# Two GNN layers with routed and dense expert layers on one core: identity products in TensorE's pauses, five norm chains instead of six, first values split on VectorE, eleven results sent inside the loop, dense biases by one product, dense layers later

## The chip, the core and the metric

One core of a Trainium2 chip runs the whole program. Its engines are TensorE (PE, with its weight loads as PEld), VectorE (DVE), ScalarE (ACT), GpSimd (POOL) and SyncE (SP, which only issues DMAs here). Each engine works through its own list in order; they meet at semaphores. The metric is device time in microseconds, median of the runs.

## The reference

Four residual layers follow each other on `x` (4096 rows of 128 numbers); each is fed the layer norm of `x`.

```python
x = x + gnn0(layernorm(x), adj)      # masked softmax attention over 4096 nodes
x = x + ffn0(layernorm(x))           # two of eight experts, chosen once from the mean row
x = x + gnn1(layernorm(x), adj)      # weights exp(e[j]) over neighbours j, e from a tanh projection
x = x + ffn1(layernorm(x))           # two of eight experts per row
# inside ffn0
out = layer_norm(mixture + x) * gamma + beta
# inside gnn1
e = tanh(input @ W + b) @ a
att = mask * exp(e - max) / sum
return att @ (input @ W)
# inside ffn1
mask = one_hot(top_k(x @ Wg + bg, 2)).sum(-2)
y = gelu(x @ W1 + b1) @ W2 + b2      # for each expert
out = sum over experts of mask * y
```

## The kernel before

The rows lie in 32 tiles of 128 rows, 4 tiles (`SUB`) to a group, 8 groups (`GROUPS`). All orders are written out by hand, engine by engine; no planner sets them. Four functions follow each other.

`prepare` and `attend` compute the first layer, up to 444 us in the profile. They call `first_root` and `last_root` but are otherwise untouched.

`mix_and_project` (444 to 540 us) has three parts. First the two experts are chosen and their weights split in high and low halves; TensorE turns groups 0 and 1 meanwhile. Then, group by group, TensorE runs `up` (12 products of 512 columns) and `down` (16 of 128 columns), ScalarE the GELUs, VectorE `add_outputs`, which also measures means and variances. Last come the norms: `scale(n, ...)` turns measured statistics of one or two pairs of groups into a reciprocal root by a chain of 15 small dependent VectorE operations (`row_statistics`, `inverse_root`). The norm of the mixture is applied by ScalarE (`normalize_outputs`), multiplied by gamma on POOL (`scale_outputs`) and added by VectorE (`add_rows`, which measures the sum for the next norm). The norm of that sum is applied by ScalarE (`normalize_sums`) for groups 0 to 5 and by VectorE for 6 and 7; `BY_ACT` is 6. `CHAINS` says how many pairs each of the six chains covers. For each pair i of groups TensorE runs `turn_again(i)` (turns), `score(i - 1)` (16 products of 2 columns) and `project(i)` (2 products of 512 columns); ScalarE copies (`keep_turned`) and takes the tanh (`keep_projection`). At the end VectorE and POOL find the largest e.

`gather_and_route` starts with a loop over levels (one here). VectorE makes weighted values, ScalarE their high half in float16 (`keep_high`), VectorE the low half (`keep_low`), piece by piece (`PIECES`); TensorE multiplies them with the kept mask, 64 products for each of 8 groups (`gather_chunk`). Between these products finished groups are normalised, gated and scattered by POOL to an HBM buffer sorted by expert (`dispatch`). The first 13 (`FIRST`) tiles of 256 sorted rows go through their expert inside the loop, at fixed hooks. POOL sends finished tiles to a second HBM buffer by indirect DMAs, two for each tile (`results`); the first `SENT` tiles are sent in the loop. SP leaves the loop when all scatters and those sends have landed and the other engines have reported, and only then loads the rows of tiles 17 to 34 (`load_rows`).

After the loop the remaining tiles k = 13 to 34 follow: `turn_rows(k + 2)`, `up(k + 1)`, `down(k)` on TensorE, GELU on ScalarE, weights, tokens and outputs on VectorE. The last group of rows is not routed: every expert is computed for it densely, `dense_up(e)` and `dense_down(e)`, and `dense_add(e)` on VectorE adds it where the row chose it (`picked`). Some of these stand between tiles (`DENSE_UP`, `DENSE_DOWN`), the rest after them. When all sends have landed, SP loads the second buffer back in seven loads; VectorE adds two results for each row, with `ADDS_BEFORE` dense adds ahead of certain groups, and SP stores the groups. The last dense add of expert 7 releases the last store.

Of the kernel before, what the change touches and what calls it, by code (L numbers as in the profile page):

```python
# [13 lines left out]
I32 = mybir.dt.int32  # L14
# [32 lines left out]
SENT = 9  # L47
# [39 lines left out]
def first_root(nc, ch, y, v, t0):  # L87


    ch.link(nc.vector.tensor_scalar(y.bitcast(I32), v.bitcast(I32), -0.5, float(0x5F3759DF - 0x40000000), ALU.mult, ALU.add))  # L90
    ch.link(nc.vector.tensor_tensor(t0, y, y, ALU.mult))
    ch.link(nc.vector.tensor_tensor(t0, v, t0, ALU.mult))
    ch.link(nc.vector.scalar_tensor_tensor(out=y, in0=t0, scalar=3.0, in1=y, op0=ALU.add, op1=ALU.mult))


def last_root(nc, ch, y, v, t0, scale=1.0):


    a, s = 0.5 * 1.000875, 0.375 * 0.5 * 1.000875 * scale
    r = math.sqrt(s)  # L100
    ch.link(nc.vector.scalar_tensor_tensor(out=t0, in0=y, scalar=-a * a * r, in1=y, op0=ALU.mult, op1=ALU.mult))
    ch.link(nc.vector.tensor_tensor(t0, v, t0, ALU.mult))
    ch.link(nc.vector.scalar_tensor_tensor(out=t0, in0=t0, scalar=-10.0 / 3.0 * r, in1=t0, op0=ALU.add, op1=ALU.mult))
    ch.link(nc.vector.scalar_tensor_tensor(out=y, in0=t0, scalar=5.0 * s, in1=y, op0=ALU.add, op1=ALU.mult))


def inverse_root(nc, ch, y, v, t0, scale=1.0):

    first_root(nc, ch, y, v, t0)
    last_root(nc, ch, y, v, t0, scale)  # L110
# [553 lines left out]
def mix_and_project(nc, io, sb, ps):  # L664

    with ExitStack() as ctx:
# [38 lines left out]
        CHAINS = (1, 2, 2, 1, 1, 1)  # L705
# [53 lines left out]
        with nc.Block() as block:  # L759
# [19 lines left out]
            def _(pool):  # L779
# [40 lines left out]
                for i in range(2, GROUPS // 2):  # L820
                    scale_outputs(i)
# [4 lines left out]
            def _(dve):  # L826
# [81 lines left out]

                def add_rows(i):
# [7 lines left out]
                def scale(n, outputs, sums):  # L917
# [7 lines left out]
                    inverse_root(nc, pc, y, v, s0)  # L925
# [25 lines left out]
                dve.wait_ge(norm_ready, 6)  # L951
# [51 lines left out]
            def _(act):  # L1003
# [60 lines left out]
                def normalize_sums(i, chains):  # L1064
                    for g in (2 * i, 2 * i + 1):
                        normalize_again(x1, g, chains, X_ROWS[i]).then_inc(xn2_act, 1)

                def keep_turned(i):
                    for g in (2 * i, 2 * i + 1):
# [89 lines left out]

# [993 lines left out]
```

## Time and profile before

| | |
|---|---|
| median of 3 runs | 803.83 us (803.75 to 805.1) |
| the profiled execution | 803.43 us |
| its span, first to last instruction | 801.7 us |
| mean granted clock of TensorE | 0.964 of full speed |
| busy: PE / DVE / ACT / POOL | 717.6 / 557.3 / 510.4 / 183.6 us |

The profiled execution's own time stands beside its span; the difference of 1.7 us lies around the first and the last instruction. A busy TensorE may run at one of two clocks, so its busy time is to be read with the granted clock of the same stretch.

### The profile page before, as it was taken

The numbers are of one execution on the slowest core, as the hardware profiler recorded it, in microseconds if no ns is written. First come the engines' busy times: TensorE is split into PE (matmuls) and PEld (weight loads), VectorE is DVE, ScalarE is ACT, GpSimd is POOL, SyncE is SP. The second block draws the span as 40 slices with busy tenths as digits, with TensorE's granted clock in tenths as the row PEclk, the third lists the DMA queues.
The fourth block names the chain that finished last, engine by engine and source line by source line (L and its number), as shares of the span: only waits on it lengthen the run. The fifth ranks groups of instructions, "written<-read, shape, count | busy, mean of one in ns | idle before, by whom it ended". The sixth has DMA issues, their size and how long they took to land. (4 is left out here: it accounts for less than half of the span.)

```text
span 801.7 us, 11503 instructions
## 1 busy us (share of the span) xinstructions
PE 717.6 (90%) x3481; PEld 419.3 (52%) x3481; DVE 557.3 (70%) x1617; ACT 510.4 (64%) x776; POOL 183.6 (23%) x224
## 2 busy tenths in 40 slices
PE   1857999999999999999996599779999999979984
PEld 1643444444444444444443499654555566667863
DVE  7785668777787887878787637855667555555538
ACT  1835888888888888888885677853233434524331
POOL 2350000000000000000000255300344465567750
PEclk9978999999999999999999599988999999999998
DMA  5208999999997898878881400004011321243126
GB/s 138 78 1 246 297 282 251 297 245 289 280 263 227 252 244 230 255 222 267 234 246 45 146 1 1 1 1 131 22 35 42 82 74 39 66 111 101 38 68 234
DMA packets 97934, 121.91 MB, mean 152 GB/s; under 512 B 8511, under 2 KB 76356, under 8 KB 97617
## 3 DMA queue, kind: packets, MB, share of 16 engines
q1 hardware_dynamic: 93840, 113.72, 50.6%
q0 software_dynamic: 4032, 7.47, 2.8%
q8 instruction: 27, 0.44, 0.2%
q14 instruction: 35, 0.28, 0.1%
HBM read 87.47 MB, written 34.60 MB: 152 GB/s over the span
## 5 line engine op out<-in xcount | busy, mean ns | idle before, releaser
L562 DVE SCALAR_TENSOR_TENSOR probs<-adj,probs 128x1024 f32<-128x1024 int32 x128 | 156.7, 1224 | 83.1 <-ACT probs L535 79.3
L485 PE MATMUL ps<-x,qT 128*128 128x512 f16 x768 | 189.1, 383 | 3.4 <-PEq L212 3.4
L535 ACT ACTIVATE probs<-ps 128x1024 f32<-128x1024 f32 x128 | 131.1, 1024 | 52.0 <-PE ps L485 52.0
L546 ACT ACTIVATE mask<-probs 128x1024 fp8e4<-128x1024 f32 x128 | 134.0, 1047 | 0.0
L497 PE MATMUL ps<-probs,v 128*128 128x512 f32 x256 | 130.7, 592 | 0.0
L485 PEld LDWEIGHTS ps<-x,qT 128*128 128x128 f16 x768 | 75.8, 99 | 95.8 <-issue 7.3
L1468 PE MATMUL ps<-mask,parts 128*128 128x512 fp8e4 x512 | 118.8, 383 | 6.6 <-DVE parts L1839 6.6
L568 DVE TENSOR_TENSOR p_lo<-probs,p_hi 128x512 f16<-128x512 f32 x128 | 87.5, 684 | 0.1
L782 POOL MEMSET hT<- 128x128 f32 x1 | 0.2, 205 | 379.2 <-POOLq L438 379.2
L543 ACT ACTIVATE p_hi<-probs 128x512 f16<-128x512 f32 x128 | 79.6, 622 | 1.9 <-DVE probs L562 1.9
L1468 PEld LDWEIGHTS ps<-mask,parts 128*128 128x128 f16 x512 | 49.7, 99 | 59.2 <-DVE parts L1839 8.3
L1799 POOL DMA_INDIRECT mixed_spill<-mask x70 | 69.2, 989 | 39.4 <-issue 26.6
L1777 POOL DMA_INDIRECT sorted_rows_spill<-rows,slots x56 | 54.9, 981 | 70.1 <-issue 45.9
L497 PEld LDWEIGHTS ps<-probs,v 128*128 128x128 f32 x256 | 48.1, 190 | 17.3
L1670 ACT ACTIVATE mask<-ps,mask 128x256 f32<-128x256 f32 x70 | 29.3, 473 | 37.3 <-PE ps L1525 36.0
L502 PE MATMUL ps<-p_lo,v 128*128 128x512 f16 x128 | 48.5, 379 | 2.8 <-DVE p_lo L568 2.8
L499 PE MATMUL ps<-p_hi,v 128*128 128x512 f16 x128 | 48.5, 379 | 0.0
L500 PE MATMUL ps<-p_hi,v 128*128 128x512 f16 x128 | 48.5, 379 | 0.0
L1525 PE MATMUL ps<-mask 128*128 128x256 f32 x140 | 37.4, 389 | 4.4 <-DVE mask L1968 3.1
L1973 DVE TENSOR_TENSOR mask<-ps,mask 128x256 f32<-128x256 f32 x35 | 14.7, 421 | 36.8 <-PE ps L1536 36.6
L1536 PEld LDWEIGHTS ps<-mask 128*128 128x128 f32 x280 | 36.5, 191 | 2.6 <-ACT mask L1670 0.8
L1536 PE MATMUL ps<-mask 128*128 128x128 f32 x280 | 36.9, 275 | 0.6 <-DVE mask L1973 0.6
(309 smaller groups left out, 1008.4 us busy)
## 6 DMA issues: line engine op xcount, KB each, us to landing
adj<-in_adj SPq DMA_DIRECT2D x128, 512.0 KB, 5.2
sorted_rows_spill<-blank SPq DMA_DIRECT2D x32, 528.0 KB
sorted_rows_spill<-blank SPq DMA_DIRECT2D x14, 330.0 KB
mask<-sorted_rows_spill SPq DMA_DIRECT2D x35, 132.0 KB, 2.4
mask<-mixed_spill SPq DMA_DIRECT2D x7, 512.0 KB, 7.3
mask<-in_x SPq DMA_DIRECT2D x4, 512.0 KB, 6.2
feat_spill<-mask SPq DMA_DIRECT2D x8, 256.0 KB, 2.0
x_feat<-in_x SPq DMA_DIRECT2D x8, 256.0 KB, 4.7
```

What stands on the lines that cost most here:

```text
L485: ins = nc.tensor.matmul(out, qT[:, q_half, j], kT[:, c, k_half * GROUP:(k_half + 1) * GROUP], start=(n == 0), stop=(n == 2))
L497: nc.tensor.matmul(out, v32[:, jp, :], probs[:, k % RING, 0:GROUP], start=(jp == 0), stop=False)
L499: nc.tensor.matmul(out, v16[:, jp, 1, :], p_hi[:, u, :], start=False, stop=False)
L535: nc.scalar.activation(probs[:, k % RING, :], ps[:, b:b + 2, :].rearrange("p b n -> p (b n)"), ACT.Exp, scale=1.0 / QK_SCALE ** 2).then_in ...
L543: nc.scalar.activation(p_hi[:, k % SLOTS, :], probs[:, k % RING, GROUP:], ACT.Copy).then_inc(hi_ready, 1)
L546: nc.scalar.activation(mask[:, k * W:(k + 1) * W], probs[:, k % RING, :], ACT.Sign, saturate=False).then_inc(mask_kept, 1)
L562: nc.vector.scalar_tensor_tensor(out=probs[:, k % RING, :], in0=adj[:, k % LOADS, :], scalar=0.0, in1=probs[:, k % RING, :], op0=ALU.is_gt ...
L568: nc.vector.tensor_tensor(p_lo[:, k % SLOTS, :], probs[:, k % RING, GROUP:], p_hi[:, k % SLOTS, :], ALU.subtract)\
L1468: ins = nc.tensor.matmul(sums_bank(c, part), parts[:, t, part, :], mask[:, (c * TILES + t) * GROUP:(c * TILES + t + 1) * GROUP], start=(t ...
L1536: ins = nc.tensor.matmul(down_out[:, h * D:(h + 1) * D], hT[:, k % SLOTS, f, h * P:(h + 1) * P], current[:, k % WEIGHTS, F + f * D:F + (f ...
L1777: nc.gpsimd.indirect_dma_start(out=io["sorted"][:, :], out_offset=bass.IndirectOffsetOnAxis(ap=slots[:, n, t:t + 1].bitcast(U32), axis=0), ...
L1799: nc.gpsimd.indirect_dma_start(out=io["mixed"][:, :], out_offset=bass.IndirectOffsetOnAxis(ap=sorted_rows[:, k, h, D:D + 1].bitcast(U32), ...
```

## The change

1. `keep_awake`: products of the identity matrix with itself, written to PSUM columns that nobody reads. 3 after `turn(0)`, 10 after `turn(1)`, 9 among the last projections, 12 after `score(3)`, 10 on entry of the level loop, 10 after the loop's last tile, 6 before `up(13)`.
2. Norms: five chains, (1, 2, 2, 2, 1) pairs. The mixture's last pair and the third pair of sums share chain 3. The last pair is centred and multiplied by gamma on VectorE beside that chain's links (`scale_centred`), scaled and added by `add_scaled`. ScalarE's `normalize_outputs(3)`, POOL's `scale_outputs(3)` and VectorE's `add_rows(3)` are gone. `add_rows(2)` stands ahead of chain 3.
3. Order of projections: `score(1)` ahead of `turn_again(2)`, `score(2)` ahead of `turn_again(3)` on TensorE; `keep_projection(1)` ahead of `normalize_sums(2)` on ScalarE.
4. Gather: the first piece has two tiles, and VectorE makes its high half.
5. `SENT` 11: two more tiles are sent in the loop, behind the last `dispatch`.
6. Dense layers: the choices are turned (k = 19) and multiplied with the biases of the eight experts (8 rows by 128) by four products (k = 20); VectorE adds them once (k = 21). SP loads these biases ahead of the row loads. `dense_add` has no bias add and reads PSUM directly; `dense_down` waits for `dense_read` of the add two experts before. Between tiles there are two ups (k = 25, 33) and one down (k = 29), where there were four ups (22, 26, 30, 34) and three downs (24, 28, 32). Four dense adds stand ahead of group sum 0, where there were two.

```diff
-SENT = 9
+SENT = 11
-    ch.link(nc.vector.tensor_tensor(t0, y, y, ALU.mult))
+    ch.mark(nc.vector.tensor_tensor(t0, y, y, ALU.mult))
+    beside(1)
+    ch.wait()
...
-        CHAINS = (1, 2, 2, 1, 1, 1)
+        CHAINS = (1, 2, 2, 2, 1)
...
-                for i in range(2, GROUPS // 2):
-                    scale_outputs(i)
+                scale_outputs(2)
...
+                def scale_centred(s):
+                    r = Z_ROWS[3] * PAIR + s
+                    t = 3 * PAIR + s
+                    ch.mark(nc.vector.scalar_tensor_tensor(out=xn[:, t, :], in0=xn[:, t, :], scalar=mean2[:, r:r + 1], in1=gamma[:, :],
+                                                           op0=ALU.subtract, op1=ALU.mult))
+                def add_scaled(g):
+                    ch.wait()
+                    dve.wait_ge(norm_ready, 4)
+                    dve.wait_ge(beta_added, g + 1)
+                    for s in range(SUB):
+                        t, r = g * SUB + s, Z_ROWS[3] * PAIR + g % 2 * SUB + s
+                        ins = nc.vector.scalar_tensor_tensor(out=x1[:, t, :], in0=xn[:, t, :], scalar=rstd2[:, r:r + 1], in1=x1[:, t, :],
+                                                             op0=ALU.mult, op1=ALU.add)
+                    ins.then_inc(x2_ready, 1)
+                    dve.wait_ge(x2_ready, g + 1)
+                    measure(x1, g, X_ROWS[3]).then_inc(x2_measured, 1)
...
-                scale(3, 4, 2)
                 add_rows(2)
-                scale(4, 4, 3)
-                add_rows(3)
-                scale(5, 4, 4)
+                scale(3, 4, 3, beside=scale_centred)
+                add_scaled(6)
+                add_scaled(7)
+                scale(4, 4, 4)
...
                 normalize_sums(1, 3)
-                normalize_outputs(3, 4)
                 keep_projection(0)
                 keep_turned(1)
-                normalize_sums(2, 5)
                 keep_projection(1)
+                normalize_sums(2, 4)
...
+                def keep_awake(bank, times):
+                    for _ in range(times):
+                        nc.tensor.matmul(ps[:, bank, P:2 * P], sb["ident"][:, :], sb["ident"][:, :], start=True, stop=True)
                 turn(0)
+                keep_awake(DOWN_BANK, 3)
                 turn(1)
+                keep_awake(DOWN_BANK, 10)
...
-                for i in range(GROUPS // 2):
-                    turn_again(i)
-                    if i:
-                        score(i - 1)
-                    project(i)
-                score(GROUPS // 2 - 1)
+                turn_again(0)
+                project(0)
+                turn_again(1)
+                score(0)
+                project(1)
+                score(1)
+                keep_awake(GATE_BANK, 3)
+                turn_again(2, 4)
+                project(2)
+                keep_awake(GATE_BANK, 2)
+                score(2)
+                turn_again(3)
+                project(3)
+                score(3)
+                keep_awake(COLUMN_BANK, 12)
...
-        PIECES = [(0, 1), (1, 2), (2, 4)] + [(t, t + SUB) for t in range(SUB, TILES, SUB)]
+        PIECES = [(0, 2), (2, 4)] + [(t, t + SUB) for t in range(SUB, TILES, SUB)]
...
-        DENSE_UP = {FIRST + 9 + 4 * e: e for e in range(4)}
-        DENSE_DOWN = {FIRST + 11 + 4 * e: e for e in range(3)}
-        ADDS_BEFORE = {0: 2, 2: 1, 4: 1}
+        BIAS_AT = FIRST + 6
+        DENSE_UP = {FIRST + 12: 0, FIRST + 20: 1}
+        DENSE_DOWN = {FIRST + 16: 0}
+        ADDS_BEFORE = {0: 4, 2: 1, 4: 1}
...
+                sp.dma_start(expert_bias, io["b2b"]).then_inc(weights_in, 16)
                 for k in range(LOADED, ROUTED_STEPS):
                     load_rows(k, rows_in[1][(k - LOADED) % LOADS], (k - LOADED) // LOADS)
...
+                    if k == BIAS_AT:
+                        pe.wait_ge(last_chosen, 1)
+                        for n in range(SUB):
+                            ins = nc.tensor.transpose(ps[0:E, SMALL_BANK, n * P:(n + 1) * P], picked[:, n, :], sb["ident"][:, :])
+                        ins.then_inc(dense_turned, 1)
+                    if k == BIAS_AT + 1:
+                        pe.wait_ge(weights_in, 96)
+                        pe.wait_ge(dense_x_ready, 2)
+                        for n in range(SUB):
+                            ins = nc.tensor.matmul(ps[:, TURN_BANK, n * P:(n + 1) * P], pickedT[:, n * P:(n + 1) * P], expert_bias, start=True, stop=True)
+                        ins.then_inc(dense_turned, 1)
...
-                    for i in range(len(PIECES)):
+                    for i in range(1, len(PIECES)):
                         keep_high(i)
...
                     dispatch(level, LAST - 1)
+                    for k in range(9, SENT):
+                        results(k)
...
                     make_values(0)
+                    dve.wait_ge(values_ready, 1)
+                    ch.mark(nc.vector.tensor_scalar(parts[:, 0:PIECES[0][1], 0, :], values[:, 0, 0:PIECES[0][1], :], 1.0 / PART_SCALE, None, ALU.mult))
...
-                    bias = weights[:, e_, 2 * F:2 * F + D].unsqueeze(1).to_broadcast([P, SUB, D])
-                    nc.vector.tensor_tensor(dense_y[:, :, :], ps[:, 4 + e_ % 2, :].rearrange("p (s d) -> p s d", d=D), bias, ALU.add).then_inc(dense_read, 1)
...
+                    if k == BIAS_AT + 2:
+                        dve.wait_ge(dense_turned, 3)
+                        last.link(nc.vector.tensor_tensor(group_of(x_tiles, LAST), group_of(x_tiles, LAST), ps[:, TURN_BANK, :], ALU.add))
+                        dve.sem_inc(dense_read, 1)
```

## Rows read from the trace of the kernel before

**Rows 1.** Stretches: length, busy us of PE, PEld, DVE, ACT, POOL, PE clock, DMA.
```profile
453.70:457.60 3.90, 3.82 (x9) 3.04 (x10) 3.28 (x11) 2.94 (x6) 0.88 (x1) 0.50 0.10 21
...
519.00:525.90 6.90, 6.90 (x22) 4.73 (x22) 6.15 (x32) 5.36 (x13) 0.00 (x0) 0.51 0.00 1
...
542.50:546.30 3.80, 3.74 (x9) 1.07 (x10) 3.66 (x8) 1.68 (x3) 0.00 (x0) 0.50 1.09 343
...
740.00:770.00 30.00, 30.00 (x203) 26.08 (x201) 15.17 (x38) 11.49 (x27) 22.36 (x24) 1.00 0.12 36
```

**Rows 2.** Timeline, start of the mixture: start us, duration us, engine, line, idle before.
```profile
448.90 1.11 PE L1132 MATMUL ps<-ident,xn 128*128 128x128 f32 x4 [1.55 <-ACT xn L1011]
...
453.78 0.79 PE L1144 MATMUL ps<-xT_hi,w_pair_lo 128*128 128x512 f32 x1 [3.77 <-DVE w_pair_lo L882]
```

**Rows 3.** Timeline, norms and projections, 511 to 536 us.
```profile
511.05 0.83 DVE L79 TENSOR_TENSOR w_all<-w_all 128x8 f32<-128x8 f32 x1
...
514.25 0.69 DVE L913 TENSOR_TENSOR x<-xn,x 128x512 f32<-128x512 f32 x1
...
517.82 1.18 DVE L82 SCALAR_TENSOR_TENSOR w_all<-w_all 128x8 f32<-128x8 f32 x1
...
518.26 2.87 PE L1206 MATMUL ps<-w_all 128*128 128x2 f32 x16 [3.00 <-ACT w_all L1082]
...
521.00 0.69 DVE L913 TENSOR_TENSOR x<-xn,x 128x512 f32<-128x512 f32 x1
...
532.16 1.96 PE L1199 MATMUL ps<-w_all 128*128 128x512 f32 x4
...
534.04 1.95 PE L1206 MATMUL ps<-w_all 128*128 128x2 f32 x16
```

**Rows 4.** Groups by line, VectorE, 511 to 529 us: busy us, mean ns.
```profile
L898 DVE BATCH_NORM_STATS2 w_all<-x 128x6 f32<-128x128 f32 x16 | 3.5, 281 | 0.1
...
L955 DVE TENSOR_SCALAR xn<-x,w_all 128x128 f32<-128x128 f32 x8 | 2.1, 338 | 0.0
```

**Rows 5.** Timeline, start of the gather.
```profile
542.53 0.42 DVE L1833 TENSOR_TENSOR values<-xn,weight 128x256 f32<-128x256 f32 x1
...
542.56 7.66 PE L1468 MATMUL ps<-mask,parts 128*128 128x512 fp8e4 x26 [6.57 <-DVE parts L1839]
```

**Rows 6.** Timeline, TensorE, last routed product and dense products.
```profile
770.85 1.13 PE L1536 MATMUL ps<-mask 128*128 128x128 f32 x8 [0.61 <-DVE mask L1973]
...
778.72 1.88 PE L1546 MATMUL ps<-mask,weights 128*128 128x512 f32 x4
...
780.44 1.95 PE L1557 MATMUL ps<-weights,mask 128*128 128x128 f32 x16
...
782.22 1.88 PE L1546 MATMUL ps<-mask,weights 128*128 128x512 f32 x4
```

**Rows 7.** The chain that ended last, end of the span: start us, us, what.
```profile
782.42 0.70 DVE mask L2046
...
784.29 0.61 DVE mask L2084
...
797.77 1.14 DVE x L2050 x4
```

**Rows 8.** Timeline, POOL, first and last of 52 sends after the loop.
```profile
707.84 0.97 POOL L1799 DMA_INDIRECT mixed_spill<-mask  x1 [3.11 <-DVE mask L1973]
...
775.39 0.97 POOL L1799 DMA_INDIRECT mixed_spill<-mask  x1 [0.30 <-issue]
```

**Rows 9.** SP, TensorE behind tile 17, and DMA issues with us to landing.
```profile
708.55 20.42 SPq L1405 DMA_DIRECT2D mask<-sorted_rows_spill  x18
...
716.20 1.13 PE L1525 MATMUL ps<-mask 128*128 128x256 f32 x4 [0.78 <-DVE mask L1968]
...
mask<-sorted_rows_spill SPq DMA_DIRECT2D x18, 132.0 KB, 2.6
...
mixed_spill<-mask POOLq DMA_INDIRECT x52, 2.6
```

More of the change, by code:

```diff
@@ L96, in last_root, with first_root @@
-def last_root(nc, ch, y, v, t0, scale=1.0):
+def first_root(nc, ch, y, v, t0, beside=lambda n: None):
+    ch.mark(nc.vector.tensor_scalar(y.bitcast(I32), v.bitcast(I32), -0.5, float(0x5F3759DF - 0x40000000), ALU.mult, ALU.add))
+    beside(0)
+    ch.wait()
+    ch.mark(nc.vector.tensor_tensor(t0, y, y, ALU.mult))
+    beside(1)
+    ch.wait()
+    ch.mark(nc.vector.tensor_tensor(t0, v, t0, ALU.mult))
+    beside(2)
+    ch.wait()
+    ch.mark(nc.vector.scalar_tensor_tensor(out=y, in0=t0, scalar=3.0, in1=y, op0=ALU.add, op1=ALU.mult))
+    beside(3)
+    ch.wait()
@@ L99, in last_root @@
+def last_root(nc, ch, y, v, t0, scale=1.0, beside=lambda n: None):
     a, s = 0.5 * 1.000875, 0.375 * 0.5 * 1.000875 * scale
     r = math.sqrt(s)
[L101 to L104, printed above, removed]
@@ L107, in inverse_root @@
-def inverse_root(nc, ch, y, v, t0, scale=1.0):
-    first_root(nc, ch, y, v, t0)
-    last_root(nc, ch, y, v, t0, scale)
+    ch.mark(nc.vector.scalar_tensor_tensor(out=t0, in0=y, scalar=-a * a * r, in1=y, op0=ALU.mult, op1=ALU.mult))
+    beside(4)
+    ch.wait()
+    ch.mark(nc.vector.tensor_tensor(t0, v, t0, ALU.mult))
+    beside(5)
+    ch.wait()
+    ch.mark(nc.vector.scalar_tensor_tensor(out=t0, in0=t0, scalar=-10.0 / 3.0 * r, in1=t0, op0=ALU.add, op1=ALU.mult))
+    beside(6)
+    ch.wait()
@@ L113, in tiles_of, with inverse_root @@
+    ch.mark(nc.vector.scalar_tensor_tensor(out=y, in0=t0, scalar=5.0 * s, in1=y, op0=ALU.add, op1=ALU.mult))
+    beside(7)
+    ch.wait()
+def inverse_root(nc, ch, y, v, t0, scale=1.0, beside=lambda n: None):
+    first_root(nc, ch, y, v, t0, beside)
+    last_root(nc, ch, y, v, t0, scale, beside)
 def tiles_of(ap):
@@ L915, in add_rows, with scale @@
                         measure(x1, g, X_ROWS[i]).then_inc(x2_measured, 1)
-                def scale(n, outputs, sums):
+                def scale(n, outputs, sums, beside=lambda n: None):
                     dve.wait_ge(z_measured, 2 * outputs)
@@ L1453, in _, with keep_awake @@
                 first_tiles = [first_ for first_, _ in PIECES]
+                def keep_awake(times):
+                    for _ in range(times):
+                        nc.tensor.matmul(up_out[:, 0:P], sb["ident"][:, :], sb["ident"][:, :], start=True, stop=True)
                 def gather_chunk(c, between):
@@ L1611, in _ @@
                 turn_rows(FIRST + 1)
+                keep_awake(6)
                 up(FIRST)
@@ L1813, in level_of @@
                     dispatch(level, LAST - 2)
-                    for k in range(5, SENT):
+                    for k in range(5, 9):
                         results(k)
                     dispatch(level, LAST - 1)
+                    for k in range(9, SENT):
+                        results(k)
                     pool.wait_ge(y_ready[0], FIRST)
```

42 lines of the change are left out of this document (23 added, 19 removed).

## The prediction

> **What bounds the kernel now.** I read the granted clock by stretch first [rows 1], then the timeline of the four engines around each place the diff touches, then VectorE's groups of that stretch, last the chain that ended last. Up to 444 us nothing changes. After that TensorE does nearly all the work, but not always at its full clock: 0.50, the lower of its two levels (1.2 of 2.4 GHz), while the first up-products of the mixture run, 0.51 over 519 to 525.9 us, 0.50 over the first 3.8 us of the gather [rows 1]; all three follow a pause, of 3.77 and 3.0 us in the first two [rows 2, 3]. Reader, see also that from 740 to 770 us TensorE is busy 30.00 of 30.00 us: there whatever is taken from TensorE shortens the stage. The end belongs to VectorE: from 782.4 us on it goes without a rest through group sums and dense adds, and the last store leaves after 798.9 us [rows 7].
>
> **A, start of the mixture.** Added: 3 and 10 identity products in pauses in which TensorE waits for ScalarE and for the low weights. One costs about 0.27 us at the low clock (four turns of the same size take 1.11), ten 2.7 us, in the pause of 3.77 us [rows 2], so nothing is pushed. If they raise the clock, the 9 products that took 3.82 us [rows 1] take half: at most 1.9 us. Less reaches the end, because the first activation follows after a table load and the second group's products wait for it. Bounds 0 and 1.9; taken 0.5, nearer to nothing, since whether such products raise the clock no row shows.
>
> **B, norms and projections.** VectorE's row now: a chain from 511.05, two adds with measuring from 514.25, a chain (with 517.82 inside), two adds from 521.00, a last chain, eight scalings [rows 3, 4]. Chain 3 thus costs 3.2 us. An add_rows costs 3.1 us (two adds of 0.69 [rows 3], eight measurings, of 16 that took 3.5 [rows 4]); twice that. The fourth chain lasts from 517.45 to 521.00, 3.55, of which 1.0 is one operation stretched to 1.18 us; the first also holds one of 0.83 [rows 3]. With 2.65 for the last chain and 2.1 for the scalings that is 17.7 us. After: add_rows(2) 3.1; one chain of double width 2.7 with eight more operations beside its links; two times add_scaled, four operations of about 0.28 and four measurings, 2.1 each; a chain 2.65; scalings 2.1. The eight beside: their price has no row. Below it is 0 (all in link pauses), above 8 times 338 ns, 2.7 [rows 4]. A chain of 15 operations takes 2.65, some 0.18 us a link, and eight scalings follow each other every 0.27 [rows 4]; I take 0.27 and another 0.1 for the link's own operation in place of 0.2: 0.17 each, 1.4 in all, half-way between the ends. Sum 16.1, a gain of 1.6; POOL's remaining product may still stretch one operation (0.5), so I count 1.1.
>
> The Trainium skill, "VectorE: DVE Perf Modes", section "The DRAIN you can't avoid", says that the next operation does not start until the pipe of the one before is empty, so work beside a link would be hidden nowhere. In this trace eight scalings of 338 ns mean take 2.1 us, not 2.7 [rows 4], so they do overlap; by the rule the sum would be 1.3 us worse.
>
> ScalarE loses eight normalisations and POOL two products; both stood ahead of what TensorE waits for. keep_projection(1) now stands ahead of normalize_sums(2), which waits for it, but chain 3 ends only about 1 us before that. On TensorE score(1) goes ahead of turn_again(2) and score(2) ahead of turn_again(3). Today, between the last scaling (529.0) and the end of the stage (536.0), a score of 1.9 comes first, then project(3) from 532.16 and score(3) 534.04 + 1.95 [rows 3]. After: turn 0.5 and its latency 0.2, copy 0.7, half of project(3) 1.0, tanh 0.8, half of score(3) 1.0, with waits 5.1 against 7.0: 1.9 more. TensorE's own work from score(0) on is four scores of 1.9, three projections of 1.96, turns and 9 identity products of 0.11 to 0.27: 16.6 us at full clock, just fitting from 515.3 to 532. Today score(0) takes 2.87 [rows 3] and the stretch 519 to 525.9 is at half clock. B: 1.1 + 1.9 = 3.0 (bounds 0 and 4).
>
> **C, start of the gather.** The low clock holds from 542.5 to 546.3 with 9 products; the first 26 take 7.66 us [rows 1, 5]. VectorE now makes the first two tiles' high parts itself: values of two tiles 0.42 [rows 5], the split between 0.2 and 0.42, next values 0.42, low part 0.42. Today's first values began at 540.8, so the first parts stand at about 542.5 as today, but two tiles at once, and without ScalarE. At full clock a product takes 0.22 us (17 of the 26 in the 3.9 us after 546.3); VectorE delivers four tiles in 1.4 us where TensorE then needs 1.75, so TensorE has 26 done at about 548.9 instead of 550.2: 1.3 us (bounds 0.2, if the clock stays low, and 1.9). The 12 products after score(3) and 10 on entry lie under VectorE's 6.4 us of end-work and cost nothing; at half clock 10 would take 2.7 and push by 0.5.
>
> **D, the tail.** Times as in today's trace. POOL idles 3.11 us up to 707.84 [rows 8]; with SENT = 11 it sends tiles 9 and 10 from 705.0 on, four sends of 1.28 to 710.2, and is 2.8 us ahead; its sends, 52 to 775.39 + 0.97 today [rows 8], end near 772.5. That is not what the end waits for: the loads of mixed rows start 777.59 and VectorE reaches them only at 784.3 [rows 7]. Price: SP leaves the loop only when send 22 has landed, 708.9 + 2.6 = 711.5; then the closing (between 0.7, which its 708.55 today lies behind POOL's 707.84, and 2.5; taken 1.7), 0.4 for the new load of 8 biases ahead of the row loads, and 2.6 until tile 17's rows are there, 716.2 [rows 8, 9]. TensorE has turned tile 17 by 715.4, and everything behind the turn in its order would wait; but the product after it starts only at 716.20, after 0.78 of waiting for VectorE [rows 9]. So 0.3 us, bounds 0 and 2.
>
> TensorE between 707 and the last routed product loses two dense downs (1.78 each: 780.44 to 782.22) and one dense up (1.72: 778.72 to 780.44) [rows 6]; the up at the last tile stood behind that product: 5.3. Added: four turns of the choices (0.5, behind last_chosen, which stands 1 us earlier; tile 20's product waits for VectorE anyway, so 0.1), four bias products (0.45 by the 0.11 of a 128x128 product, bounds 0.4 and 1.1). Without dense work between them tiles cost 2.1 instead of 2.05, 0.2 in all. ScalarE's copy of the turned choices (0.6) and VectorE's one bias add (0.69) lie in stretches where both wait for TensorE. The last routed product ends 771.98 [rows 6] less 5.3 plus 0.1, 0.5, 0.2, 0.3: 767.8. From there up(2) waits 0.5 for its activation and four experts take 3.5 each (778.72 to 782.22 [rows 6]): the fourth down ends 782.3, dense_add(4), now 1.3 instead of 1.78 because the bias add of 0.7 is gone, at 783.6. Then seven group sums of 1.32 and three dense adds of 1.3: 13.2, against 784.2 to 798.9 today, 14.7 [rows 7]. VectorE ends 796.8 instead of 798.9; 2.1, rounded down to 1.8 for TensorE's waits on dense_read (a down now waits for the add two experts before).
>
> **Sum.** 0.5 + 3.0 + 1.3 + 1.8 = 6.6. The profiled execution took 803.43 for its span of 801.7, 0.4 under the median of 803.83. 803.43 less 6.6 is 796.8; 797.2 beside the median. A change of 0.2% (1.6 us) is about what a measurement of this kernel can tell.
>
> **Rivals.**
> 1. The identity products don't move the clock. For it: no row shows such products in a pause. Against: the clock fell after a pause of 3.0 us [rows 3], and the new order leaves none longer than 1 us in that stretch. Then A is 0, C 0.2, B about 1.5 (order and chain remain, part of the stretch is slow): gain 3.5, 800.3.
> 2. The routed stage does not shorten, because rows come late or because activation and product follow each other tile by tile. Then seven downs stand behind the last tile: 771.98 + 14.5 + 1.3 + 13.2 = 801.0 instead of 798.9; D is a loss of 2.1, the total 2.7, 801.1. It decides where the last routed product ends less than 2.1 us earlier than today. Against it: 30.00 of 30.00 busy [rows 1].
> 3. Both: 804.2, no change.
> 4. The operations beside the chain are hidden nowhere: eight whole ones of 338 ns, VectorE's row 1.3 longer, 798.5. The DRAIN rule of the Trainium skill's page cited above would have it so.
> 5. Slower: in the new order TensorE does many small products between waits, the clock falls at the first score and stays low through the projections. The 16.6 us then are 27.6 by what low clock costs (a score 2.87 in place of 1.95 [rows 3], a projection 3.4, four turns 1.1), the stage ends 7 us later than today, the gather gains nothing: 5.6 net of D's 1.8 and a little, 809.4. It is slower than before from about 19 us of low clock in that stretch; today there are 6.9.
>
> **How the numbers follow.** Chances: the sum 0.50 (795.2 to 799.0), rival 4 0.07, rival 1 0.18, rival 2 0.13, rival 3 0.07, rival 5 0.05. Faster 0.88, same 0.07, slower 0.05. The range 794.5 to 801.5 holds the sum with its bounds, rivals 4 and 1 and most of 2; rivals 3 and 5 and the edges are left out.
>
> **What would show it.** A: clock 1.00 before 457 us. B: no stretch of 0.50 between the first score and the gather; eight STT between the chain's links; score(3) ends near 532. C: first 26 gather products in about 6.4 us. D: POOL without a pause at 705; row loads near 714 in today's times; last routed product near 768; group sums starting at about the same place, the end 2 us nearer. Wrong would be, above all, a low clock in the projections or a last routed product that doesn't move.

## The result

The changed kernel takes 801.14 us (median of 5, 799.72 to 802.63), the kernel before 803.83 (803.54 to 805.11): ratio 0.9955, 95% interval [0.9941, 0.9968]. It is faster by 0.45%, 2.7 us, where 6.6 were forecast: a small difference, but its interval lies clear of 1. The profiled execution of it took 802.50 for a span of 800.8, 0.93 less than the profiled one of before; the rest of the 2.7 lies in the other executions (802.50 to the median 1.36, before's profiled to its median 0.40). They differ in the granted clock: its mean is 0.971 in the two slowest of the five and 0.975 to 0.980 in the other three. Where in the program that arises, only profiles can show.

To see where the time went, I read five marks in each trace: (1) TensorE's gate products behind the mixture, (2) VectorE's copy of the scores, (3) the turn of the first sums, behind the gather's first 72 products, (4) the first turn behind the loop, (5) VectorE's last additions. In the timeline of the kernel before (start us, duration us):

```profile
509.22 0.29 PE L1176 MATMUL ps<-wg,w_all 128*128 128x8 f32 x2
...
536.03 0.23 DVE L977 COPY w_all<-ps 128x64 f32<-128x64 f32 x1 [3.98 <-PE ps L1206]
...
559.98 1.07 PE L1481 MATMUL ps<-w_turn,sumsT 128*128 128x129 f32 x8
...
707.28 0.65 PE L1515 MATMUL ps<-ident,mask 128*128 128x128 f32 x4 [2.13 <-DVE mask L1973]
```

And in that of the changed kernel:

```profile
508.16 0.29 PE L1216 MATMUL ps<-wg,w_all 128*128 128x8 f32 x2
...
534.70 0.23 DVE L1011 COPY w_all<-ps 128x64 f32<-128x64 f32 x1 [4.30 <-PE ps L1248]
...
559.20 1.07 PE L1539 MATMUL ps<-w_turn,sumsT 128*128 128x129 f32 x8
...
706.48 0.65 PE L1573 MATMUL ps<-ident,mask 128*128 128x128 f32 x4
...
796.85 1.12 DVE L2126 SCALAR_TENSOR_TENSOR x<-ps,mask,x 128x128 f32<-128x128 f32 x4
```

The last mark before is 797.77 + 1.14 [rows 7]; the mixture's first up-product starts at 453.78 [rows 2] and 453.52. So the changes by stretch, in us gained, are 0.26 up to the first up-product, 0.80 from it to mark 1 (55.44 to 54.64), 0.27 from 1 to 2 (26.81 to 26.54), -0.55 from 2 to 3 (23.95 to 24.50), 0.02 from 3 to 4, 0.14 from 4 to 5 (91.63 to 91.49): 0.94 in all. The 0.26 can't be told from chance: in the profiles of the runs below the first up-product starts between 452.68 and 455.74, since the first layer, in which all of them do the same, ends with up to 3 us of difference.

The changed kernel by stretches, columns as in [rows 1]:

```profile
453.70:457.60 3.90, 3.90 (x20) 3.16 (x21) 3.33 (x9) 3.62 (x7) 1.16 (x1) 1.00 0.11 22
...
516.00:519.40 3.40, 3.40 (x6) 1.29 (x6) 3.28 (x17) 0.69 (x1) 0.00 (x0) 0.51 0.00 0
519.50:529.60 10.10, 9.75 (x72) 8.23 (x71) 7.70 (x35) 6.21 (x13) 0.00 (x0) 1.00 0.01 2
529.70:533.00 3.30, 3.30 (x7) 1.41 (x6) 0.70 (x9) 0.89 (x2) 0.00 (x0) 0.50 0.00 0
533.10:537.40 4.30, 4.30 (x38) 4.16 (x38) 1.91 (x13) 2.10 (x4) 0.38 (x1) 1.00 0.00 0
540.00:543.30 3.30, 3.30 (x18) 3.30 (x17) 3.22 (x7) 2.16 (x4) 0.05 (x1) 0.50 0.99 308
543.60:547.40 3.80, 3.80 (x20) 1.78 (x20) 3.69 (x7) 1.89 (x3) 0.00 (x0) 1.00 1.18 309
```

The mixture now starts at 1.00, where 0.50 stood [rows 1]. In the projections the clock is low twice, 3.4 and 3.3 us, instead of once 6.9. The gather's first products run at 1.00, but look at what lies ahead of them in the timeline:

```profile
534.52 2.92 PE L1196 MATMUL ps<-ident 128*128 128x128 f32 x24
539.72 4.10 PE L1511 MATMUL ps<-ident 128*128 128x128 f32 x20 [2.27 <-issue]
...
540.49 0.42 DVE L1914 SCALAR_TENSOR_TENSOR parts<-parts,values 128x256 f16<-128x256 f16 x1
...
543.65 6.64 PE L1526 MATMUL ps<-mask,parts 128*128 128x512 fp8e4 x30
```

The first low parts are there at 540.49 + 0.42, 1.6 us earlier than before, of which 1.3 are the earlier mark 2. TensorE is then in the ten identity products on entering the loop (20 records, two to a product). They began after a pause of 2.27 us, at the low clock, took 4.10, and the gather starts 2.7 us behind its data. Before, it started at 542.56 [rows 5]: the parts come earlier now, the products later.

The tail, in the changed kernel's timeline:

```profile
713.23 16.95 SPq L1458 DMA_DIRECT2D mask<-sorted_rows_spill  x15
...
715.60 0.44 PE L1573 MATMUL ps<-ident,mask 128*128 128x128 f32 x2 [1.13 <-DMA mask<-sorted_rows_spill]
...
732.45 1.15 PE L1697 MATMUL ps<-mask 8*128 8x128 f32 x8
...
738.63 1.13 PE L1583 MATMUL ps<-mask 128*128 128x256 f32 x4 [0.56 <-DVE mask L2043]
...
762.13 1.13 PE L1583 MATMUL ps<-mask 128*128 128x256 f32 x4 [0.98 <-DVE mask L2043]
...
767.83 1.05 PE L1594 MATMUL ps<-mask 128*128 128x128 f32 x8
...
775.28 3.36 SPq L1493 DMA_DIRECT2D mask<-mixed_spill  x7
...
785.00 0.69 DVE L2163 TENSOR_TENSOR mask<-mask 128x512 f32<-128x512 f32 x1
```

The last routed product ends 62.4 us behind mark 4, before 64.7 ([rows 6], 771.98 less 707.28). VectorE's first sum starts 78.5 behind it, before 76.9 (784.21). From there to the end VectorE needs 13.0 instead of 14.7.

### The profile page after: what moved, and what is told of

Read it like the earlier page. It is cut to its first block and busy times, and to the rows that moved or that the text cites. A ratio compares the mean times of both kernels' runs of the same rounds, so it can differ in the third digit from the quotient of the medians.

```text
span 800.8 us, 11757 instructions
## 1 busy us (share of the span) xinstructions
PE 732.7 (92%) x3613; PEld 435.2 (54%) x3613; DVE 552.4 (69%) x1608; ACT 507.3 (63%) x767; POOL 181.7 (23%) x222
## 5 line engine op out<-in xcount | busy, mean ns | idle before, releaser
L1526 PE MATMUL ps<-mask,parts 128*128 128x512 fp8e4 x512 | 116.9, 379 | 0.0
```

What stands on the lines that cost most here:

```text
L1526: ins = nc.tensor.matmul(sums_bank(c, part), parts[:, t, part, :], mask[:, (c * TILES + t) * GROUP:(c * TILES + t + 1) * GROUP], start=(t ...
```

## The experiments

All are measured beside the kernel before on the same chip; its median there lay between 803.83 and 805.16, so runs are compared by their ratios. "Opening" is the stretch from mark 2 to 3, "projections" from 1 to 2, "tail" from 4 to 5, each in the run's own trace.

| run | median (range) us | ratio to before | projections | opening | tail |
|---|---|---|---|---|---|
| before | | | 26.81 | 23.95 | 91.63 |
| changed kernel | 801.14 (799.72 to 802.63) | 0.9955 [0.9941, 0.9968] | 26.54 | 24.50 | 91.49 |
| no_entry | 802.43 (798.96 to 803.66) | 0.9962 [0.9946, 0.9978] | 24.73 | 23.70 | 91.46 |
| bridge | 801.02 (799.54 to 803.17) | 0.9948 [0.9932, 0.9965] | 28.02 | 23.48 | 91.48 |
| no_products | 807.54 (802.40 to 813.36) | 1.0033 [1.0006, 1.0061] | 24.36 | 23.25 | 93.48 |
| sums_early | 800.69 (798.07 to 801.58) | 0.9949 [0.9935, 0.9964] | 23.34 | 24.50 | 90.19 |
| dense_back | 800.42 (797.59 to 801.96) | 0.9945 [0.9926, 0.9963] | 24.94 | 24.45 | 90.69 |
| sent9 | 801.57 (799.81 to 803.06) | 0.9962 [0.9949, 0.9974] | 25.02 | 24.36 | 91.59 |
| no_tail_products | 802.72 (799.63 to 804.95) | 0.9977 [0.9962, 0.9993] | 23.35 | 24.52 | 93.80 |
| start_and_sums | 799.60 (795.19 to 803.38) | 0.9929 [0.9904, 0.9953] | 29.57 | 22.47 | 89.25 |
| all_three | 800.34 (795.27 to 803.82) | 0.9934 [0.9913, 0.9955] | 29.58 | 22.48 | 89.39 |
| fill_pauses | 797.23 (794.83 to 799.72) | 0.9914 [0.9892, 0.9936] | 23.33 | 22.48 | 89.49 |
| fill_scores | 798.51 (796.08 to 799.49) | 0.9918 [0.9900, 0.9936] | 25.66 | 23.50 | 90.12 |
| layers_late_filled | 796.71 (794.83 to 799.76) | 0.9902 [0.9880, 0.9924] | 23.34 | 22.47 | 89.29 |

Read the column of the projections first. From the changed kernel down to all_three, no_products apart, TensorE is given the same work up to score 3, and yet the stretch takes 23.3 to 29.6 us in these nine profiles, by how long the clock was low in that one execution: not at all in sums_early and no_tail_products, 13 us in start_and_sums. The first layer adds up to 3 us of its own. So a difference of medians here says little of an edit elsewhere; the stretch that the edit touches says it, and of each run there is one such profile.

**no_entry and bridge: the entry to the gather.**

```diff
-                    keep_awake(10)          # on entering the loop; no_entry: none, bridge: 4
+                    keep_awake(4)
-                keep_awake(COLUMN_BANK, 12) # behind the last score; bridge: 20
+                keep_awake(COLUMN_BANK, 20)
```

> Without the ten identity products on entering the gather. Theory 1 (they stand in the way): in the changed kernel the first parts are there at 540.9 us and the first gather product starts at 543.65, behind ten products of 0.41 us. Here it starts near 541.0; the clock is low for some 3.6 us, in which 8 or 9 products of 0.43 us get done, so 13 are done where the changed kernel has 9: 0.9 us faster than the changed kernel, about 800.2. Rival (they pay, by raising the clock): the first product starts near 541, but the stretch of low clock costs more than the ten did: 1 us slower or more, 802. Second rival (the start does not bound the gather, later waits do): the stage ends where it does in the changed kernel, 801.1.

> 20 products after the last score instead of 12, 4 on entering the gather instead of 10, so that TensorE has work from 534.5 to 540.7 us without a pause of 2.3. Theory 1: the clock does not fall at 540.0, the gather starts near 541.0 at 1.00 instead of 543.65, 2.6 us faster than the changed kernel, about 798.5. Rival (the clock falls whatever TensorE does there): 4 products at 0.41 and the first gather products at 0.43, 0.3 to 0.9 faster, 800.5. Second rival (later waits bound the gather): start near 541 at full clock, end of the stage unmoved, 801.1.

In the timeline of no_entry:

```profile
539.23 8.97 PE L1526 MATMUL ps<-mask,parts 128*128 128x512 fp8e4 x32 [3.51 <-DVE parts L1913]
```

In that of bridge, VectorE's first values, the four products and the gather's first:

```profile
541.13 0.43 DVE L1907 TENSOR_TENSOR values<-xn,weight 128x256 f32<-128x256 f32 x1 [2.49 <-POOL xn L1837]
...
541.41 1.13 PE L1511 MATMUL ps<-ident 128*128 128x128 f32 x8 [1.53 <-issue]
542.62 2.10 PE L1526 MATMUL ps<-mask,parts 128*128 128x512 fp8e4 x8
```

And two stretches of bridge:

```profile
516.00:525.00 9.00, 9.00 (x37) 7.69 (x36) 8.32 (x42) 5.05 (x11) 0.00 (x0) 0.50 0.00 1
535.00:550.00 15.00, 13.08 (x83) 8.56 (x84) 11.06 (x32) 6.05 (x11) 0.80 (x5) 1.00 0.62 173
```

Without the entry products the gather starts 0.05 us behind its data and the opening is 0.80 shorter, where theory 1 said 0.9. With work nearly through the pause the clock stays at 1.00 and the stretch from VectorE's first values to mark 3 falls from 19.72 to 17.70. The opening gains only 1.0 of the 2.6 us that theory 1 asked, since the values themselves start 5.8 us behind the copy of the scores instead of 4.8: 20 products end 4.7 us after the last score, and the loop opened only then. The medians hide both effects; in bridge's profile the clock was low for 10 us in the projections, 9.00 of them shown above.

**no_products and no_tail_products: do the products pay?** no_products runs every loop of `keep_awake` zero times; no_tail_products drops those at the loop's end:

```diff
-                    keep_awake(10)          # behind the last steps of the loop
...
-                keep_awake(6)               # ahead of up(FIRST)
```

> The changed kernel with all its identity products left out. Theory (they help only in the mixture's start, worth 1.0 us at its end, and lose 0.9 on entering the gather, with the clock in the projections falling with them and without them): within 0.5 us of the changed kernel, 801.1, clock low three times, 3.4 us and more each. Rival (they hold the clock in the projections, where it is low 6.9 us today against 2 times 3.4): the stretch from the first score on is low for 6.9 us or more in one piece, score 3 ends 1 to 3 us later, 802.5 to 804.

> The changed kernel without the 10 identity products at the loop's end and the 6 after it; all others stay. Without any identity product the times spread from 802.4 to 813.4 and the clock was 0.74 from 710 to 720 us. Theory (it is there that they pay): the clock falls between 704 and 720 us in the profile or, by the spread, in some executions, median 803 or more, highest over 806. Rival (the spread came from the mixture's start or the projections): clock 1.00 from 700 us on, 0.2 us faster than the changed kernel since the six push the first up-product by 0.18, 801.

Two stretches of no_products:

```profile
709.80:715.40 5.60, 5.54 (x18) 4.94 (x19) 1.20 (x5) 0.84 (x2) 3.77 (x5) 0.51 0.35 88
455.70:459.40 3.70, 3.66 (x9) 2.90 (x10) 3.07 (x10) 2.73 (x6) 0.71 (x1) 0.52 0.10 21
```

And one of no_tail_products:

```profile
704.00:710.00 6.00, 4.43 (x12) 3.14 (x11) 2.56 (x6) 0.84 (x2) 4.78 (x5) 0.56 0.17 57
```

Both of my readings of no_products fell. Without products the changed kernel is 0.3% slower than the kernel before, not level with its own 801, and the projections of the profiled execution are not what costs (24.36). What its trace shows is the mixture's start at 0.52 again (first up-product to mark 1 55.31 instead of 54.64) and 0.51 in the routed tiles. no_tail_products puts a number on the latter, for one execution: tail 93.80 instead of 91.49, 2.3 us. The ratio goes the same way, by less than the theory said (median 802.72 for 803 or more, highest 804.95 for over 806). In the kernel before the same pauses stand there and its profiled execution kept 1.00 through them. The slowest executions without products (813.36, mean clock 0.951 against 0.967 in the profiled one) lost more, in places that no profile here shows.

**sums_early, dense_back, sent9: the tail.**

```diff
-        ADDS_BEFORE = {0: 4, 2: 1, 4: 1}
+        ADDS_BEFORE = {0: 3, 1: 1, 3: 1, 5: 1}                # sums_early

-        DENSE_UP = {FIRST + 12: 0, FIRST + 20: 1}
-        DENSE_DOWN = {FIRST + 16: 0}
+        DENSE_UP = {FIRST + 9 + 4 * e: e for e in range(4)}    # dense_back, ADDS_BEFORE {0: 2, 2: 1, 4: 1}
+        DENSE_DOWN = {FIRST + 11 + 4 * e: e for e in range(3)}

-SENT = 11
+SENT = 9                                                      # sent9
```

> The changed kernel with the first group sum one dense addition earlier, and the other additions one sum later. Theory (VectorE's order sets the end: it idles 2.38 us before each of four dense additions between 773 and 785 and only then begins the 13 us of sums): the first sum begins when the mixed rows land, near 782, one sum fits ahead of the addition at 783.7, the last store leaves 1.3 us earlier, 799.8. Rival (the mixed rows land only near 785, their loads being seven at once): the sum waits and holds the addition back, with it the third next product of TensorE, no gain or a loss up to 1.3: 801.1 to 802.4.

> The changed kernel with four dense ups and three dense downs back in the routed tiles, as before the change; biases still by one product, eleven results in the loop. Measured from the first turn after the loop to VectorE's last addition the kernel before takes 91.6 us, the changed one 91.5. Theory (moving the layers gives nothing: the routed product ends earlier but seven layers instead of five stand behind it, and VectorE's sums wait for the fourth of those that are left): last routed product 3 to 4 us later than in the changed kernel, first sum at the same place within 0.5, stretch 91.2, time as the changed kernel's, 801.1. Rival (the term D of the prediction): the stretch is 1.8 longer, 93.3, time 803.

> The changed kernel with nine results sent in the loop, not eleven. Theory (the sends don't bound the end, since VectorE reaches the sums after the dense addition at 783.7 to 784.9; SP leaves the loop 2.6 us sooner and tile 17 no longer stalls TensorE beyond the 0.8 that it waited before): the loads of mixed rows start 2.3 us later, the first sum does not wait, the stretch from the first turn after the loop to VectorE's last addition is 0.2 to 0.4 shorter than 91.5. Rival (two more sends on POOL push the mixed rows behind the dense addition): the first sum waits for a load, the stretch is 0.5 us or more longer.

The fourth dense addition and the first sum, in the timeline of sums_early:

```profile
777.11 1.13 DVE L2126 SCALAR_TENSOR_TENSOR x<-ps,mask,x 128x128 f32<-128x128 f32 x4 [2.38 <-PE ps L1612]
778.39 0.69 DVE L2163 TENSOR_TENSOR mask<-mask 128x512 f32<-128x512 f32 x1
```

The last addition ahead of the sums and the first sum in dense_back:

```profile
781.22 1.13 DVE L2126 SCALAR_TENSOR_TENSOR x<-ps,mask,x 128x128 f32<-128x128 f32 x4 [2.38 <-PE ps L1612]
782.50 0.69 DVE L2163 TENSOR_TENSOR mask<-mask 128x512 f32<-128x512 f32 x1
```

TensorE behind tile 17 in sent9, and SP's loads of mixed rows:

```profile
714.76 1.13 PE L1583 MATMUL ps<-mask 128*128 128x256 f32 x4 [0.78 <-DVE mask L2043]
...
774.82 3.26 SPq L1493 DMA_DIRECT2D mask<-mixed_spill  x7
```

One sum moved ahead of the fifth dense addition takes 1.30 off the tail: VectorE's order, not TensorE, set the end, as its theory had it, to the tenth. Layers back in the tiles: the last routed product comes 3.6 us later (66.0 behind mark 4), and yet the first sum 0.8 earlier (77.7) and the tail 0.80 shorter than the changed kernel's, not 1.8 longer. The theory that moving them gives nothing comes nearer than its rival, but it too is 0.5 off (91.2). So moving them later costs 0.8, and what else the change did to the tail is worth 0.94 (91.63 to 90.69). With nine sends the rows of tile 17 do not hold TensorE (it waits 0.78 for VectorE, as in [rows 9]), but the last routed product ends 62.5 us behind mark 4, as in the changed kernel, and the tail is 91.59: neither the 0.2 to 0.4 shorter of its theory nor the 0.5 longer of its rival. The two sends were to bring the loads of mixed rows 2.3 us forward. They bring 0.25: the loads start 69.05 behind mark 4 with nine sends (774.82) and 68.80 with eleven (775.28), and the sums wait for the dense additions in both.

**start_and_sums, all_three, fill_pauses, fill_scores, layers_late_filled: what the three errors are worth.**

```diff
-                keep_awake(COLUMN_BANK, 12)
+                keep_awake(COLUMN_BANK, 15)                   # all five, and 4 on entering
-        ADDS_BEFORE = {0: 4, 2: 1, 4: 1}
+        ADDS_BEFORE = {0: 3, 2: 1, 4: 1, 6: 1}                # dense layers back: {0: 1, 2: 1, 4: 1, 6: 1}
                 turn_again(0)
+                keep_awake(GATE_BANK, 2)                      # the fill_ runs and layers_late_filled
                 project(0)
-                turn_again(1)
+                turn_again(1, 3)
...
-                keep_awake(GATE_BANK, 3)                      # fill_scores: for these 3 and the 2 ahead of score(2), 2 within each of scores 0 to 2
```

all_three, fill_pauses and fill_scores have the dense layers back in the tiles and were measured side by side on one chip; the other two have them late and come from two other chips.

> 15 identity products after the last score, 4 on entering the gather, and the sums spread: one before the fifth dense addition two sums earlier than now. Theory: entering the loop is not delayed (20 products delayed it by 1.0 us, since they ended 4.7 us after the last score where the loop opens after 3.7), the gather starts when its first parts are there, at 1.00, and the stretch from VectorE's copy of the scores to the end of the first 72 products takes 22.5 us instead of 24.5; the stretch after the loop takes 89.4 instead of 91.5; 797.0 in all. Rival (the pause before the four products is still enough for the clock to fall): 24.0 and 89.4, 798.5. Second rival (the second mixed load lands after the first sum): the stretch after the loop 90.2.

> The version with 15 and 4 identity products and spread sums, and the dense layers back in the tiles (four ups, three downs), with one dense addition ahead of the first sum. Theory (the two gains of the tail add up: 0.8 for the layers back, and sums begun as soon as mixed rows are there): the first sum begins 72.8 to 75 us after the first turn behind the loop, the stretch from there to VectorE's last addition is 87 to 88 instead of 91.5, start of the gather as in the run with 15 and 4; about 796 with the projections' clock as it falls, 794 where it holds. Rival (the mixed rows, loaded 2.7 us later when the layers are back, land after 77 us): first sum at 77 and the stretch 89.5 or more.

> The same, with two identity products in the pause of 0.6 us before the first projection and three in the pause of 0.9 us before the second turned group. The stretch from the gate's column products to VectorE's copy of the scores took 23.3 us in the executions in which the clock held, 24.4 to 29.6 where it was low for 3 to 13 us. Theory P (pauses ahead of the scores let it fall): 1.00 from 510 to 540, stretch 23.3 to 23.6, and the times come together, the highest within 3 us of the lowest. Theory S (it falls on the scores themselves, 16 weight loads with products of two columns each): low again for 3 us or more in the profile or, by the spread of the times, in others, 795 to 803.

> As the run with filled pauses, and the three and two identity products beside score 2's turn moved into the scores, two in the middle of each of the first three. Theory S: clock 1.00 from 510 to 540, stretch 23.5 to 24.2 (one product more than before, and six stand in the way), times within 3 us of each other. Theory P: no better than with the pauses alone. Third possibility (the clock falls whatever TensorE does in this stretch): low for 3 us or more here too, spread as wide as in the changed kernel.

> The changed kernel with its layers late, 15 and 4 identity products around the entry to the gather, spread sums, and the two pauses before the first scores filled with two and three products: the run with 15 and 4 and spread sums, plus the filled pauses alone. Theory (filling the pauses keeps the long stretches of low clock away, in whichever kernel it is done): highest time under 800.5, where the run without it reached 803.4 and 803.8 in the like kernel with the layers back; median 797, faster than the changed kernel by 3 us or more. Rival (the filled kernels drew well by chance; the clock of this stretch does not depend on those two pauses): some times again above 801.5, median near 799.6. In both, from the first turn after the loop to the last addition 89.3 us, from VectorE's copy of the scores to the end of the first 72 products 22.5.

The projections of start_and_sums, as one stretch:

```profile
515.00:528.00 13.00, 13.00 (x52) 10.88 (x52) 11.32 (x57) 5.97 (x13) 0.00 (x0) 0.51 0.00 1
```

The first sum in the timeline of all_three:

```profile
782.84 0.69 DVE L2163 TENSOR_TENSOR mask<-mask 128x512 f32<-128x512 f32 x1 [0.65 <-DMA mask<-mixed_spill]
```

The projections as a stretch of fill_pauses:

```profile
510.00:540.00 30.00, 27.66 (x177) 20.44 (x177) 23.65 (x108) 18.54 (x37) 2.07 (x6) 1.00 0.10 29
```

A part of them in fill_scores, and the start of its gather:

```profile
516.30:519.70 3.40, 3.40 (x6) 1.47 (x6) 3.28 (x16) 0.69 (x1) 0.00 (x0) 0.50 0.00 0
...
540.40:543.40 3.00, 3.00 (x9) 1.07 (x8) 2.93 (x6) 1.53 (x3) 0.00 (x0) 0.50 1.10 356
```

And the whole of them in layers_late_filled:

```profile
511.00:541.00 30.00, 27.66 (x180) 20.70 (x179) 23.60 (x110) 18.83 (x38) 2.45 (x7) 1.00 0.08 22
```

Opening and tail of start_and_sums came out as expected (22.47 and 89.25 for 22.5 and 89.4). Its median, 799.6 for 797.0, missed; its profile has the low clock in the projections, 29.57 us. all_three does not add the 0.8 of the layers, 89.39 for 87 to 88: the addition ahead of the sums starts 73.1 us behind mark 4, then the first sum waits 0.65 for its mixed rows, which land by 74.9. Its theory fell, and the rows came 2 us sooner than its rival said; layers late or back come within 0.2 us of each other once the sums are spread (89.25 and 89.29 late, 89.39 and 89.49 back; fill_scores, 90.12, waited 0.9 longer for the rows of tile 17).

Then the clock. Without the two filled pauses, start_and_sums and all_three reach above 800 us in 9 of 19 executions, and both profiles show 0.51 and 0.54 over 515 to 528 us although TensorE is busy 13.00 of 13.00 there. With them, in three kernels, 18 executions stay under 799.8 and two profiles show 1.00 throughout. Side by side on one chip it is 6 of 12 above 800 without the fill and 0 of 12 with it, and those six have mean granted clocks of 0.969 to 0.978, the five of all_three under 798 0.980 to 0.984. So, as far as 18 executions against 19 tell, the fill keeps the long stretches away, with layers late and with layers back. It does not bring the times together as theory P said: fill_pauses spreads over 4.9 us, not 3. Nor does it keep all low clock away: in fill_scores the clock is 0.50 for 3.4 us right behind score 0, though two products stood within that score. Theory S as I put it fell, and theory P's "1.00" is not certain either. In fill_scores the clock falls at the gather too, 0.50 from 540.40 to 543.40, with the same 15 and 4 products; its opening is 23.50, where the other four runs with them have 22.47 or 22.48. layers_late_filled came out as its theory had it (796.7 for 797, highest 799.76). It has the lowest ratio: its interval lies below that of the changed kernel, but overlaps those of the two other filled kernels.

## Why the prediction was right in sign and 4 us short

The time lies inside the range, near its upper edge, but not because the terms came out. In the profiled executions A, B, C and D gave 0.80, 0.27, -0.55 and 0.14 for 0.5, 3.0, 1.3 and 1.8.

**A** was forecast as 0.5 and is 0.80, with bounds of 0 to 1.9: the 3 and 10 products raised the clock before the first up-product, and without them (no_products) it is low there again and 0.67 is lost. Rival 1, that they do not move the clock, falls here, in the routed tiles (2.3) and at the gather.

**B** was forecast as 3.0. VectorE's row is what I worked out: from mark 1 to its last scaling 19.78 us before, 18.56 after, 1.22 for the 1.1. Eight operations beside a chain's links cost 1.10 us, for which I took 1.4. In VectorE's timeline of the changed kernel, the ends of a chain of the same width that has no operations beside it, then the chain that has them, with one of them:

```profile
504.38 0.17 DVE L90 TENSOR_SCALAR w_all<-w_all 128x16 int32<-128x16 int32 x1
...
506.06 0.17 DVE L961 SCALAR_TENSOR_TENSOR w_all<-w_all 128x16 f32<-128x16 f32 x1
...
514.78 0.17 DVE L90 TENSOR_SCALAR w_all<-w_all 128x16 int32<-128x16 int32 x1
514.86 0.35 DVE L928 SCALAR_TENSOR_TENSOR xn<-xn,w_all,gamma 128x128 f32<-128x128 f32 x1
515.12 0.17 DVE L93 TENSOR_TENSOR w_all<-w_all 128x16 f32<-128x16 f32 x1
...
517.56 0.17 DVE L961 SCALAR_TENSOR_TENSOR w_all<-w_all 128x16 f32<-128x16 f32 x1
```

From 514.78 to 517.56 are 2.78 us for eight links with an operation of 0.35 beside each; without, the same eight take 1.68 (504.38 to 506.06). The rule of the Trainium skill, "VectorE: DVE Perf Modes", section "The DRAIN you can't avoid", by which rival 4 came out, does not hold here: the operation starts 0.08 after the link ahead of it, whose record lasts 0.17, and the next link starts 0.34 after the first, where the two records together last 0.52. The section's own exception, for a next operation that is not held, is what the trace shows.

Where the clock held (sums_early, no_tail_products) the projections take 23.34, 3.47 less than before. So B as a whole is worth what I said where the clock holds. How much of that is the new order and how much the clock, these runs do not separate: the kernel before has 6.9 us of low clock in this stretch, and no profile of it without. The step that failed is "no stretch of 0.50 between the first score and the gather": in the profiled execution the two low stretches leave 0.27 of it. The nine profiles with identical work up to there gave 23.3 twice, 24.7, 24.9, 25.0, 26.5, 28.0 and 29.6 twice; their middle, 25.0, is 1.8 better than the one profile of before. Rival 5 was right in that the clock can fall behind the first score. That it stays low through the projections is wrong for the changed kernel's own profile, but start_and_sums and all_three come near it, and there B is a loss of 2.8. Without identity products the kernel is the slower one that it foresaw, though no profile shows that it is by that mechanism.

**C** was forecast as +1.3 and is -0.55. The parts came when I said, TensorE did not: "the 12 products after score(3) and 10 on entry ... cost nothing; at half clock 10 would take 2.7 and push by 0.5" is the step that failed. At the low clock one costs 0.41 us, ten 4.1: a product of the identity leaves two records, and I had priced it by a turn, which leaves one. And they start only when the loop opens, 1.2 before the data is ready, so they push by 2.7. I took their cover from VectorE's 6.4 us of work without asking when TensorE may begin them. Without them +0.25 is left (23.95 to 23.70), with 15 and 4 +1.48 in four profiles and +0.45 in the fifth, fill_scores.

**D** was forecast as 1.8 and is 0.14. Right: the loads of rows at 713.23 (forecast about 714 less 0.8), the stall of tile 17 (1.13 for 0.78, so 0.35 for 0.3), 13.0 us of sums and additions at the end (13.2). Wrong is the sum for the last routed product, 2.3 us earlier behind mark 4 instead of 4.2. With the 5.3 that I took for the dense work that left, what came in its place is 3.0 us, tile 17's 0.35 among it, and not 1.1. The four bias products take 1.15, two records each, for 0.5. The turns of the choices take 0.60 and save 0.27 of a wait, so 0.3 for 0.1. The six identity products ahead of the first up push it by 0.18, where I took nothing. And without dense work between tiles TensorE waits for VectorE's copies, 0.56 at 738.63 and 0.98 at 762.13; a wait of 0.61 ahead of the last product [rows 6] is gone and one of 0.83 is 0.93, which makes 1.0, where I allowed 0.2. In dense_back, with the layers in the tiles, neither of the two waits stands and the 0.61 is back. Seven layers instead of five then put the first sum 1.6 us later than before, which the shorter sums just pay back. For the 10 and 6 products at the loop's end the forecast had no term: without them one tail is 2.3 longer, though the kernel before kept its clock there. Rival 2 set its point at 2.1 us; with 2.3 the case lies next to it, and its "total 2.7" is, by chance, the result.

## What to carry to other kernels

In these runs identity products paid where they ended before the data arrived (at the mixture's start, at the loop's end, 15 and 4 at the gather) and cost where the next work had to wait for them (10 on entering the gather) or the opening of the loop did (20 behind the last score). So ask first when the engine may start them, and price them at the low clock, 0.41 us here, since they may have to run at it. Work moved out of one engine's stage may have been cover for another engine's latency in it: before moving it, look for the copies that ran under it. And where VectorE ends the kernel, look at its order of operations: moving one sum was worth 1.3 us here, moving two dense layers out of TensorE's tiles lost 0.8.

## What the runs showed of the hardware that was not expected

The clock can be low for long while TensorE is, by the profile, never idle: 0.51 over 13 us, busy 13.00, with projections, scores (a weight load for every two columns), turns and identity products in them; the last pause ahead of them was 0.88 us. And it falls in different places in executions of the same instructions. The Trainium skill, "TensorE: Matmul & The Clock Gate", section "What's actually happening", says that what the chip observes runs freely and is not set going by the kernel. The nine profiles with the same work up to score 3 fit that, with 23.3 to 29.6 us for one stretch, but no run here shows that it is the cause. Why bridge, start_and_sums and all_three drew the three longest stays open, as does which of the two filled pauses counts.
